# Pair products of sixteen steps summed by TensorE in 32-column quadrants

### What does this kernel compute?

```python
def _L0_rec_ref(x, W):
    F = x.shape[1]
    idx_i, idx_j = np.triu_indices(F, k=1)
    xi = x[:, idx_i, :]
    xj = x[:, idx_j, :]
    left = jnp.einsum('bpd,pde->bpe', xi, W)
    return jnp.sum(left * xj, axis=-1)
e = jnp.stack([tbl_0[ids[:, 0]], ..., tbl_31[ids[:, 31]]], axis=1)   # (1024, 32, 64)
z = _L0_rec_ref(e, L0_rec_W)                                        # (1024, 496)
h = jnp.concatenate([z, dense_ctx], axis=1)                         # (1024, 512)
h = jnp.maximum(h @ W_top1 + b_top1, 0.0)                           # 512 x 512
h = jnp.maximum(h @ W_top2 + b_top2, 0.0)                           # 512 x 256
y = h @ W_top3                                                      # 256 x 1
```

### Which lines change?

Sixteen steps with eight right fields, of blocks 9 to 0, change their form ("column" steps). TensorE now holds two pairs' W (64x128) and streams the transposed x (64 partitions, 128 samples), so the 128 partitions of the result are two pairs times 64 elements and its columns the batch: eight matmuls of 128 columns in the place of two of 512. VectorE multiplies the same 128x1024 elements, now with the transposed x. The sums over the partitions are matmuls with a 128x32 matrix that has two columns of ones: eight per step, each accumulating into one of four groups of 32 output partitions, in a PSUM bank that holds two tiles of 128 features; they are issued three steps later, for two steps at a time. ScalarE and VectorE sum nothing of these steps, and ScalarE copies the two finished tiles. Two tiles of z are left to be transposed, where four were. The rows of W_top1 are loaded in the new order of the features, in many DMAs in the place of one. The share of ScalarE in the other steps is larger (up to 5 pairs of a bank), GpSimd folds only from block 3 on, and the filler matmuls lie in other places.

```diff
 MOVED_BLOCK = 8
-FOLD_BLOCK = 5
+COLUMN_FULL = ((9, 0), (7, 0), (7, 1), (6, 0), (6, 1), (5, 0), (5, 1), (4, 0), (4, 1), (3, 0), (3, 2), (2, 0), (2, 1), (1, 0), (1, 2), (0, 0))
+FOLD_BLOCK = 3
 FOLD_WIDTHS = (DIM // 2, DIM // 4)
 SUM_LAG = {False: 1, True: 4}
+Z_LAG = 6
+QUADS, QUAD = 4, 32
+TILE_PIECES = PART // 2
+TILE = -1
+ADD_LAG = RING
 W_FIRST, W_CHUNK = (6,), 8
-TURN_BANKS = 2
+EARLY_TURNS = 6
 GATHER_BOUND = 8
-FILL_BLOCKS = range(6, 11)
+FILL_BLOCKS = range(8, 11)
 TURN_AHEAD = 2
-Z_LAG = 6
-
+COPY_AHEAD = 2
 
...
 def act_share(block, number):
 
-    return 1 if block >= 10 else 3 if block > FOLD_BLOCK or number % 2 else 2
+    if block >= 10:
+        return 1
+    if block >= MOVED_BLOCK:
+        return 3
+    if block > FOLD_BLOCK:
+        return 5
+    return 3 if block or number % 2 else 2
 
...
-    def __init__(self, number, block, j, count, pieces, banks, fields):
-        self.block, self.j, self.count, self.pieces, self.banks, self.fields = block, j, count, pieces, banks, fields
+
+    def __init__(self, number, block, j, count, pieces, banks, fields, column):
+        self.number, self.block, self.j, self.count, self.pieces = number, block, j, count, pieces
+        self.banks, self.fields, self.column = banks, fields, column
         self.near = fields is not None
-        self.fold = not self.near and block <= FOLD_BLOCK and not (block == 0 and j + 2 * BANK_PAIRS > FIELDS)
-        self.act = count if self.near else min(act_share(block, number), count if count > 2 else count // 2)
+        self.fold = not self.near and not column and block <= FOLD_BLOCK and not (block == 0 and j + 2 * BANK_PAIRS > FIELDS)
+        self.act = 0 if column else count if self.near else min(act_share(block, number), count if count > 2 else count // 2)
         self.places = []
...
             half = 1 if m == MOVED_BLOCK and n == 0 else 0
-            steps.append(Step(len(steps), m, j, count, [(0, half, 2 * m, j, count), (1, 1, 2 * m + 1, j, count)], 2, None))
+            steps.append(Step(len(steps), m, j, count, [(0, half, 2 * m, j, count), (1, 1, 2 * m + 1, j, count)], 2, None,
+                              (m, n) in COLUMN_FULL))
...
+    turned = {row for step in steps if step.column for bank in range(2) for row in step.pairs_of_bank(bank)}
+    features = [row for row in range(FEATURES) if row not in turned]
+    columns = [step.number for step in steps if step.column]
+    groups = [tuple(columns[n:n + 2]) for n in range(0, len(columns), 2)]
+    pieces, filled = [], [0, 0]
+    for group in groups:
+        first = 0 if filled[0] <= filled[1] else 1
+        those = []
+        for s, side in zip(group, (first, 1 - first)):
+            for n in range(steps[s].count // 2):
+                those += [Piece(s, bank, n, 2 * side + bank, *divmod(filled[side] + n, QUAD // 2)) for bank in range(2)]
+            filled[side] += steps[s].count // 2
+        pieces += sorted(those, key=lambda p: (p.tile, p.q, p.quad))
+    assert len(pieces) % TILE_PIECES == 0 and filled[0] == filled[1] and len(features) % PART == 0
+    assert all(a.tile <= b.tile for a, b in zip(pieces, pieces[1:]))
+    return halves, steps, features, pieces, groups
+
+HALVES, STEPS, FEATURES_OF_Z, PIECES, GROUPS_OF_TWO = plan()
...
+def w1_loads():
+
+    loads, place = [], {}
+    for at, row in enumerate(FEATURES_OF_Z):
+        place[row] = divmod(at, PART)
+    for p in PIECES:
+        rows = STEPS[p.step].pairs_of_bank(p.bank)[2 * p.n:2 * p.n + 2]
+        for h, row in enumerate(rows):
+            place[row] = (ZK + p.tile, QUAD * p.quad + 2 * p.q + h)
+    for row in range(FEATURES):
+        tile, part = place[row]
+        if loads and loads[-1][:2] == (tile, part - loads[-1][2]):
+            loads[-1] = (tile, loads[-1][1], loads[-1][2] + 1, loads[-1][3])
+        else:
+            loads.append((tile, part, 1, row))
+    return loads
+
+W1_LOADS = w1_loads()
+
...
-    few = step.count <= BANK_PAIRS // 2 and step.block < min(FILL_BLOCKS) + 2
-    return 256 if few or step.block in FILL_BLOCKS and s == first_step(step.block) else 0
-
-def last_step_of_tile(k):
-
-    return max(s for s, step in enumerate(STEPS) if any(PART * k <= c < PART * (k + 1) for c in step.columns()))
+    if step.count <= BANK_PAIRS // 2 and step.block <= FOLD_BLOCK:
+        return 256
+    return 256 if step.block in FILL_BLOCKS and s == first_step(step.block) else 0
+
...
+def turn_bank(u):
+
+    return u % 2 if u < EARLY_TURNS or TRANSPOSES[u][0] > ADDED_AT else 0
+
...
+        adder = sb("adder", [PART, 2 * QUAD - 2])
...
-            sp.dma_start(w1[:, :, :], W_top1.rearrange("(k p) n -> p k n", p=PART)).then_inc(w1_in, 16)
+            for tile, part, count, row in W1_LOADS:
+                sp.dma_start(w1[part:part + count, tile, :], W_top1[row:row + count, :]).then_inc(w1_in, 16)
...
+            def add_group(group):
+
+                pe.wait_ge(prod_ready, group[-1] + 1)
+                pe.wait_ge(adder_made, 2)
+                those = [p for p in PIECES if p.step in group]
+                for p in those:
+                    if p.tile and p is PIECES[TILE_PIECES * p.tile]:
+                        pe.wait_ge(tile_copied, p.tile)
+                    last = nc.tensor.matmul(zt_acc[QUAD * p.quad:QUAD * p.quad + QUAD, p.tile, :],
+                                            adder[:, QUAD - 2 - 2 * p.q:2 * QUAD - 2 - 2 * p.q],
+                                            prod[:, p.step % PROD_RING, p.bank, 2 * p.n:2 * p.n + 2, :]
+                                            .rearrange("p n b -> p (n b)"),
+                                            start=(p.q == 0), stop=(p.q == QUAD // 2 - 1), skip_group_check=True)
+                last.then_inc(added if group in ADDED_GROUPS else tile_ready, 1)
+
             def add_tile(k, outs):
 
-                pe.wait_ge(turned_copied, TILE_USE[k] + 1)
+                if k < ZK:
+                    pe.wait_ge(turned_copied, TILE_USE[k] + 1)
+                else:
+                    pe.wait_ge(tile_copied, k - ZK + 1)
                 for o in outs:
                     last = nc.tensor.matmul(h1_acc[o], w1[:, k, PART * o:PART * o + PART], zT[:, k, :],
-                                            start=(k == KT - 1), stop=(k == 0))
+                                            start=(k == ZK), stop=(k == 0))
...
+                for group in GROUPS_OF_TWO:
+                    if group[-1] == s - ADD_LAG:
+                        add_group(group)
                 if s < RING:
                     pe.wait_ge(masked, max(p + 1 for p, (r, _) in enumerate(found_banks) if r == s))
                 if fill_columns(s):
                     fill(s % RING, fill_columns(s))
                 if s == first_step(step.block):
                     pe.wait_ge(turned_copied, FIELD_USE[step.block] + 1)
-                for n, ((bank, half, i, j, count), place) in enumerate(zip(step.pieces, step.places)):
-                    for load in sorted({load_of(place), load_of(place + count - 1)} - loads_seen):
-                        pe.wait_ge(w_in[load], 16)
-                        loads_seen.add(load)
-                    at = slice(DIM * half, DIM * half + DIM)
-                    k = n if step.near else 0
-                    x = x_stat[at, i // 2, :] if half == i % 2 else x_moved[at, :]
-                    last = nc.tensor.matmul(left[:, s % RING, bank, k:k + count, :].rearrange("p n e -> p (n e)"),
-                                            x, w[at, DIM * place:DIM * (place + count)], start=True, stop=True)
+                if step.column:
+                    for n in range(step.count // 2):
+                        for (bank, half, i, j, count), place in zip(step.pieces, step.places):
+                            await_w(place + 2 * n, 2)
+                            at = slice(DIM * half, DIM * half + DIM)
+                            last = nc.tensor.matmul(left[:, s % RING, bank, 2 * n:2 * n + 2, :].rearrange("p n b -> p (n b)"),
+                                                    w[at, DIM * (place + 2 * n):DIM * (place + 2 * n + 2)],
+                                                    x_stat[at, i // 2, :], start=True, stop=True)
+                else:
+                    for n, ((bank, half, i, j, count), place) in enumerate(zip(step.pieces, step.places)):
+                        await_w(place, count)
+                        at = slice(DIM * half, DIM * half + DIM)
+                        k = n if step.near else 0
+                        x = x_stat[at, i // 2, :] if half == i % 2 else x_moved[at, :]
+                        last = nc.tensor.matmul(left[:, s % RING, bank, k:k + count, :].rearrange("p n e -> p (n e)"),
+                                                x, w[at, DIM * place:DIM * (place + count)], start=True, stop=True)
                 last.then_inc(left_ready, 1)
...
+            early = [ZK + k for k in range(ZT)] + list(reversed(range(1, ZK)))
```

(116 more changed lines are left out.)

41 lines of the change are left out of this document (25 added, 16 removed).

### What does the profiler show before the change?

One profiled execution on the slowest core, in us unless ns is written; L12 is line 12 of the kernel. 1 busy time (PEld: TensorE's weight loads), 2 busy tenths in 40 slices (PEclk: granted clock), 3 DMA queues, 4 the chain that ended last, 5 costly groups with the idle time before them and its releaser, 6 DMA issues.

```text
span 79.4 us, 1401 instructions; the slowest of 8 cores (78.6 to 79.4 us)
## 1 busy us (share of the span) xinstructions
PE 69.5 (87%) x318; PEld 36.5 (46%) x318; DVE 60.7 (76%) x99; ACT 50.6 (64%) x385; POOL 59.0 (74%) x91
## 2 busy tenths in 40 slices
PE   2998897696899699999999799888999999896980
PEld 2394556273255234933344152313592464591950
DVE  0383662746899999769999999999989967995311
ACT  0000601203364569699999799999999999986310
POOL 4479998999899988999840699999999999940000
DMA  0949999999999999999999960000000000000000
GB/s 17 175 128 264 277 244 227 236 337 352 313 285 325 311 292 301 268 319 283 314 268 302 258 242 15 0 0 8 0 0 4 0 0 0 0 0 0 0 0 0
DMA packets 8649, 12.64 MB, mean 159 GB/s; under 512 B 2137, under 2 KB 2906, under 8 KB 8642
## 3 DMA queue, kind: packets, MB, share of 16 engines
q1 hardware_dynamic: 6834, 11.55, 51.2%
q0 software_dynamic: 768, 0.79, 4.5%
q10 hardware_dynamic: 1040, 0.23, 2.0%
HBM read 12.56 MB, written 0.00 MB: 158 GB/s over the span
## 4 chain that ended last, share of the span: by engine, by line
PE 36%; DVE 32%; issue 21%; ACT 7%; DVEq 1%; POOL 1%; POOLq 0%; ACTq 0%
DVE prod L459 20%; PE left L355 11%; PE left L396 11%; DVE z L472 10%; ACT prod L545 6%; PE left L362 6%; PE left L418 2%; PE left L345 1%; PE turned L369 1%; PE left L369 1%; PE turned L326 1%; DVE prod L436 1%; PE turned L338 1%; PE turned L426 1%; ACT x_stat L536 1%
## 5 line engine op out<-in xcount | busy, mean ns | idle before, releaser
L545 ACT ACTIVATE prod<-prod 128x64 f32<-128x64 f32 x180 | 43.4, 246 | 3.3 <-DVE prod L459 3.3
L459 DVE TENSOR_TENSOR prod<-left,rows 128x1024 f32<-128x1024 f32 (+3 forms) x36 | 37.0, 1038 | 3.4 <-PE left L396 2.7
L396 PE MATMUL left<-w,x_stat 64*128 64x512 f32 (+4 forms) x174 | 36.8, 503 | 2.3 <-DVE prod L459 0.7
L545 ACT ACTIVATION_READ_ACCUMULATOR prod<-prod 128x1 f32 x180 | 34.4, 191 | 0.0
L306 POOL TENSOR_TENSOR prod<-prod 128x192 f32<-128x192 f32 (+7 forms) x38 | 24.5, 666 | 5.3 <-DVE prod L459 3.8
L296 POOL DMA_INDIRECT rows<-in_tbl,ids_sb x24 | 22.9, 956 | 5.3 <-issue 4.0
L396 PEld LDWEIGHTS left<-w,x_stat 64*128 64x128 f32 x174 | 15.7, 185 | 16.6 <-issue 8.1
L472 DVE TENSOR_REDUCE z<-prod 128x10 f32<-128x640 f32 (+9 forms) x36 | 17.0, 478 | 0.0
L362 PE MATMUL left<-ident 128*128 128x256 f32 (+2 forms) x30 | 12.4, 497 | 1.6 <-POOL ident L286 1.5
L536 ACT COPY x_stat<-turned 128x128 f32<-128x128 f32 x16 | 4.0, 258 | 11.7 <-PE turned L326 10.6
L295 POOL MEMSET pause<- 128x470 f32 x21 | 10.7, 507 | 0.0
(11 more groups left out here) (34 smaller groups left out, 22.6 us busy)
## 6 DMA issues: line engine op xcount, KB each, us to landing
w<-in_W SPq DMA_DIRECT2D x30, 256.0 KB
whole<-in_tbl SPq DMA_DIRECT2D x8, 224.0 KB
w<-in_W_top SPq DMA_DIRECT2D x1, 1024.0 KB, 16.3
w<-in_W_top SPq DMA_DIRECT2D x1, 512.0 KB, 15.1
rows<-in_tbl,ids_sb POOLq DMA_INDIRECT x24, 6.9
whole<-in_tbl ACTq DMA_DIRECT2D x8, 26.0 KB
w<-in_W SPq DMA_DIRECT2D x1, 192.0 KB
w<-in_W SPq DMA_DIRECT2D x1, 64.0 KB
```

Of the source, the lines that this page charges most:

```text
L396: last = nc.tensor.matmul(left[:, s % RING, bank, k:k + count, :].rearrange("p n e -> p (n e)"), x, w[at, DIM * place:DIM * (place + count ...
L459: nc.vector.tensor_tensor(out.rearrange("p h n e -> p h (n e)"), factor.rearrange("p h n e -> p h (n e)"), fields.unsqueeze(1).broadcast_t ...
L545: last = nc.scalar.activation(terms, terms, ACT.Copy, accum_out=z[:, col:col + 1])
```

### How long did it take before?

| | |
|---|---|
| time, median of 3 runs | 80.87 us (80.44 to 81.31) |
| the profiled execution | 81.24 us, span 79.4 us |
| PE busy (matmul) | 69.5 us, 87% |
| DVE busy | 60.7 us, 76% |
| ACT busy | 50.6 us, 64% |
| POOL busy | 59.0 us, 74% |
| the chain that ended last, by engine | PE 36%, DVE 32%, issue 21%, ACT 7% |
| DMA | 12.64 MB, busy in the first 60% of the span |
| granted TensorE clock | 1.00 on all cores |

### What happened to the run time?

New time over old: 1.077, so slower.

The changed kernel is slower: 86.99 us (86.81 to 87.15, 4 runs) against 80.66 us for the kernel before on the same chip, a ratio of 1.077 (95% interval 1.070 to 1.085). 74.0 to 84.0 us was predicted, and 77.2 us as the likeliest. Some executions of a kernel take over 1.5% longer, with a fallen granted clock on some cores; the ratios and intervals leave them out.

What follows compares the result with a forecast made beforehand. VectorE was taken to set the pace between about 22 and 70 us, with TensorE becoming the pacemaker or near it after the change. 80.9 - 8.5 + about 4.8 given back = 77.2 us, range 74.0 to 84.0.

Steps and rivals of the forecast that it cites:

- The work of VectorE that goes away: Sixteen steps: VectorE loses five unfolded sums (4.0 us), eleven folded (3.7 us), about 1 us more; 8 to 9 us, all on path.
- The price of the narrow matmuls: TensorE, each column step: product 1.0 us, sum 0.5 to 1.0 us; 0.6 to 1.1 us more per step, 10 to 18 in all.
- The rival named for the other side: Column-step sums: quadrants run one after another, 1.9 us each; end near 94 or 84 us; slower by over 1%: 0.24.
- The slack of TensorE: During the steps: "some slack", without a size, set with fewer fillers and VectorE's given-up time against TensorE's added 10 to 18 us.

### Why was the prediction wrong?

**The main cause.** The change put 438 more matmul records on TensorE, which had 1.7 us of idle time left in the 35 us where they went, and the kernel lost 6.3 us (80.66 to 86.99 us) in two ways. About 2.7 us is TensorE's own work: with longer pauses between GpSimd's gathers, and so without a stall, the changed kernel took 83.68 us where the kernel before took 80.9 us (ratio 1.034), and in the changed kernel itself the die without a stall ended 2.1 us later than before. The rest, about 3.5 us by the ratios 1.077 and 1.034 (the two dies of the changed kernel differ by 3.3 us, 84.1 and 80.8 us), is a stall of one die between 36 and 42 us. In it TensorE, VectorE and ScalarE are held up while GpSimd issues gathers every 1.6 us; there was none when they came every 2.0 us.

**The work of VectorE that goes away: no part of the miss.** The prediction took the sums of sixteen steps off VectorE, 8 to 9 us. The sums that VectorE does itself fell from 17.0 to 9.2 us of recorded time, 7.8 us. Counted once where instructions overlap, its busy time from the step that pairs neighbouring fields of blocks 8 to 15 to the last step fell by less, from 32.9 to 29.4 us, in a stretch that grew. The saving was real but no longer mattered: VectorE now waits for TensorE.

**The price of the narrow matmuls: right.** It was put at 1.0 us for the products of a column step and 0.5 to 1.0 us for its sums. Measured: 1.09 us and 0.50 us (1.01 us for the 32 records of two steps). That is 32 ns per sum record, though the weight load of one lasts 109 ns, and the first MLP matmuls load one set of weights every 117 ns: the four groups of 32 output partitions do work side by side. In the Trainium skill, the page "TensorE: Matmul & The Clock Gate", section "Measured speedup vs the span model", gives 2.38 times for three column tiles (32 columns of weights each, 512 moving columns). The trace agrees in kind, with 117 / 32 = 3.7 for four (128 moving columns). The rival named for the other side, that the four groups run one after another and a step's sum costs 1.9 us, did not happen.

**The slack of TensorE: the step that failed.** The prediction took VectorE's 8.5 us off the time and had TensorE give back about half of it, 4.8 us, for 77.2 us. It set no number on TensorE's slack, and there was next to none. Here is the same stretch, from the step that pairs neighbouring fields of blocks 8 to 15 to the end of the last step on TensorE, first before, then after on core 6 of the die without a stall (start:end, length, busy PE, PEld, DVE, ACT, POOL; clock, DMA share, GB/s):

```profile
33.40:68.50 35.10, 33.45 (x147) 14.10 (x146) 32.86 (x49) 34.23 (x281) 29.21 (x45) 1.00 0.40 117
```

```profile
32.00:70.40 38.40, 38.40 (x574) 28.07 (x573) 29.37 (x35) 19.57 (x151) 13.86 (x22) 1.00 0.41 112
```

Before, three engines were nearly full: TensorE busy 33.5 of 35.1 us, VectorE 32.9, ScalarE 34.2. The change relieved two of them and loaded the third, which had 1.7 us left. Taken line by line, the sums added 8.6 us of TensorE time here, the products went from 26.8 to 28.0 us, and four fewer filler calls (matmuls whose results nobody uses) took back 2.6 us. With overlaps counted once TensorE's busy time rose by 4.95 us: 1.65 us of it filled the idle time, and the stretch became 3.3 us longer with TensorE busy in all of it. The prediction's own figure contradicted its sum. TensorE was to need 48 to 54 us from 20 us on, so its steps would end at 68 to 74 us, while the sum puts the end of the steps at 71 - 8.5 + 4.8 = 67.3 us. On core 6 they ended at 70.4 us. Added to that, in order, are 2.9 us of early MLP matmuls and 7.3 us of what comes after: 80.6 us, the span of that core. The early MLP matmuls now lie on the chain; before, the chain ran over ScalarE's last sums instead, and TensorE waited 0.35 us for them. The sum should have ended with the slowest engine's own end and not with the relief of another.

**That TensorE sets the end was shown twice.** With W_top1 loaded by one DMA, the changed kernel's die without a stall ended at 81.2 us. Without four of its filler calls, 2.9 us on the chain, it ended at 77.5 us (on core 0, 0.9 us of the difference arose ahead of them). With three quarters of the sum matmuls left out, 6 us of TensorE, it ended at 75.8 us. Even then the kernel took 81.1 to 81.2 us in its shortest runs, level with the 81.3 us of before, as the other die stayed 1.9 us behind and its slowest core also had a clock of 0.978. And with only the last eight steps in the new form and the old fillers, so that no die stalled and the clock held, it took 83.41 us: 2 us above the kernel before. There TensorE was busy for 19.8 of the 20 us from 50 to 70 us, VectorE for 15.2 and ScalarE for 10.7.

**The stall: not foreseen at all.** The prediction had no term for it. Two rivals fell. With W_top1 in one DMA in place of 54 the time was 85.9 us and one die still 2 to 3 us behind. With half of W loaded the gaps stayed, on one core with the DMA engines at only 23 to 32%, and three cores of that die ended at 83.8 to 84.2 us beside 80.6 to 81.4 us. What moved the stall was GpSimd. With its pauses between gathers cut (one every 1.24 us), three engines of one die stood nearly still from about 15 us until about 36 us or later, beyond the last gather, and that die ended at 104.6 to 108.5 us; the kernel before did the same, 103.0 to 106.2 us. With longer pauses the dies came level, 80.4 and 81.2 us. What the pauses themselves write is not it: the stall grew when they were cut. So at one gather every 1.6 us the kernel before, with its 318 matmul records, had no stall, and the change, with up to 32 of them in a microsecond while the gathers still ran, had one. In these runs both were needed, close gathers and column steps beside them: at the same spacing, but with column steps only after the gathers, no gap between matmuls was longer than 0.7 us on any core and the dies were level. The sum records alone are not it, as 1.9 us of the difference stayed with three quarters of them left out.

**What stays open.** By which path a gather holds up the other engines was not measured; that it is how they get their instructions would fit the "issue" gaps between matmuls that wait for nothing, but no run isolates it. The spacing was not varied on one and the same chip from 1.6 to 2.0 us: the run with longer pauses was on a chip where the changed kernel as it is was not run, though the kernel before did stall there at 1.24 us. Nor does any run say why one die suffers and the other does not, or why it was cores 0 to 3 in the runs of the changed kernel itself and cores 4 to 7 in all the experiments that stalled.

### What carries over to other kernels?

When a change moves work from one engine to another, write down how much room the receiving engine has in that very stretch, by the windows of the profile, and end the sum with the new slowest engine's own end, including what used to run beside the old one and now lies on the chain. An engine can be 95% busy beside two others that are as full, as TensorE was here (33.45 of 35.1 us), and then to relieve those two gains little. When one die ends microseconds behind the other at the full clock in every run, compare the same piece of program on a core of each die: where the gaps stand between instructions that wait for nothing, no other engine of the program explains them. Here the spacing of GpSimd's gathers did, and it is the first thing to vary.

### What did the hardware show that was not expected?

- With gathers issued by GpSimd every 1.24 us, TensorE, VectorE and ScalarE of all cores of one die stood nearly still (one core had ten microseconds with not one instruction), while the other die ran as usual: 105.1 us against 78.4 us (medians of the dies) in the kernel before. At 2.0 us apart there was no such effect in the changed kernel, at 1.6 us only where its dense stream of matmuls met the gathers.
- Narrow fp32 matmuls in four groups of 32 output partitions take 32 ns per record, 1.01 us for 32; the products from two halves of the partitions with 128 columns each take 1.09 us for 16 records, 68 ns each.
- With fewer fillers and only the last eight steps in the new form, one core's TensorE was busy for 0.35 of the 2 us from 40 to 42 us, and its granted clock was 0.84 in the next 2 us and 0.50 in the 2 us after. Where TensorE was the slowest engine itself, four filler calls could go and the clock stayed at 0.997 or more in the profiled execution.
